# Subject weights selected by products, a rearranged start, earlier quantizer weights and three early fetch rounds

**Profiler page.** The page is one execution under the profiler, slowest core; times in us unless marked ns, Lnnn a source line. Parts: engine busy times, 40 slices in busy tenths (PEclk is TensorE's granted clock), DMA queues, the critical chain, the costliest instruction groups (busy, mean ns, idle before and its releaser), DMA issues.

```text
span 257.9 us, 4585 instructions
## 1 busy us (share of the span) xinstructions
PE 212.9 (83%) x1441; PEld 186.0 (72%) x1441; DVE 149.7 (58%) x478; ACT 118.6 (46%) x231; POOL 94.0 (36%) x108
## 2 busy tenths in 40 slices
PE   0599698989999999999999699997013889999862
PEld 0369587768999999999999499996001668888651
DVE  0964888633899544454444636756910146777762
ACT  1152124146666666666746228651000146777652
POOL 3000000377656766542024004477777771000000
PEclk9997999999999999999999779999655599999997
DMA  6989999244678999979437514576533331000011
GB/s 207 402 319 318 416 413 416 64 122 121 185 205 236 336 297 288 297 252 280 145 105 213 196 41 149 154 216 203 160 102 102 109 103 55 20 20 25 20 41 41
DMA packets 24775, 47.66 MB, mean 185 GB/s; under 512 B 4272, under 2 KB 16432, under 8 KB 24368
## 3 DMA queue, kind: packets, MB, share of 16 engines
q1 hardware_dynamic: 19104, 33.87, 36.7%
q0 software_dynamic: 4608, 13.38, 19.5%
q10 hardware_dynamic: 1040, 0.13, 0.3%
HBM read 34.78 MB, written 17.83 MB: 204 GB/s over the span
## 4 chain that ended last, share of the span: by engine, by line
PE 56%; DVE 16%; issue 9%; DMA 5%; POOL 5%; POOLq 4%; ACT 3%; SPq 1%; ACTq 1%; DVEq 0%
PE ps L473 20%; PE ps L482 10%; POOLq L317 4%; PE ps L463 4%; PE ps L535 4%; PE ps L561 4%; PE ps L520 3%; POOL xg_area L310 2%; DMA xg_area<-in_w_down 2%; PE ps L528 2%; POOL xgT_area L310 2%; DVE cond_sel L741 2%; DMA cond_w<-in_cond 1%; PE ps L369 1%; PE ps L377 1%
## 5 line engine op out<-in xcount | busy, mean ns | idle before, releaser
L473 PE MATMUL ps<-xgT_area,wt_area 128*128 x632 | 79.1, 280 | 1.3 <-ACT xgT_area L634 1.3
L473 PEld LDWEIGHTS ps<-xgT_area,wt_area 128*128 128x128 f32 x632 | 76.6, 196 | 2.6 <-issue 1.8
L295 POOL DMA_INDIRECT xg_area<-xf_rows,slot_token x48 | 45.8, 953 | 66.9 <-DMA xf_rows<-scores 43.4
L622 ACT COPY wt_area<-W 128x512 f32 x79 | 44.9, 618 | 3.5 <-issue 3.5
L482 PE MATMUL ps<-W,h 128*128 x158 | 42.1, 390 | 2.5 <-DVE h L936 2.5
L310 POOL DMA_INDIRECT xgT_area<-y_rows,fetch x24 | 23.0, 958 | 43.0 <-PE ps L473 20.1
L936 DVE TENSOR_TENSOR h<-sg,ps 128x256 f32<-128x256 f32 (+1 forms) x40 | 16.7, 417 | 37.3 <-ACT sg L639 37.2
L945 DVE TENSOR_SCALAR y_area<-ps,w_col 128x256 f32<-128x256 f32 x79 | 34.5, 479 | 5.3 <-PE ps L482 1.7
L482 PEld LDWEIGHTS ps<-W,h 128*128 128x128 f32 x158 | 27.8, 197 | 5.1 <-issue 3.0
L639 ACT ACTIVATE sg<-ps 128x256 f32<-128x256 f32 (+1 forms) x40 | 15.2, 381 | 27.8 <-PE ps L473 27.6
L634 ACT COPY xgT_area<-ps 128x512 f32<-128x512 f32 x24 | 14.1, 586 | 24.1 <-PE ps L463 24.1
(11 more groups left out here) (157 smaller groups left out, 286.4 us busy)
## 6 DMA issues: line engine op xcount, KB each, us to landing
W<-in_experts SPq DMA_DIRECT2D x8, 1536.0 KB, 14.3
y_rows<-y_area SPq DMA_DIRECT2D x39, 256.0 KB, 3.1
y_rows<-in_experts SPq DMA_DIRECT2D x16, 320.0 KB
X<-in_x SPq DMA_DIRECT2D x1, 1024.0 KB, 6.2
xf_rows<-xgT_area SPq DMA_DIRECT2D x1, 1024.0 KB, 5.5
out<-X SPq DMA_DIRECT2D x8, 128.0 KB, 1.7
W<-in_experts SPq DMA_DIRECT2D x1, 768.0 KB, 7.2
xg_area<-xf_rows,slot_token POOLq DMA_INDIRECT x48
```

The source lines that it names most:

```text
L295: nc.gpsimd.indirect_dma_start(xg[:, s % XR, t, :], None, xf_dram, bass.IndirectOffsetOnAxis(slot_token[:, 2 * s + t:2 * s + t + 1], 0)).t ...
L473: mm = T.matmul(halfbank(2 + s % 2)[:, t, c * P:(c + 1) * P], w_now[:, s % 2, t, at:at + INTER], xgT[:, bass.ds(xs[t], 1), k, :], start=(k ...
L622: ins = A.copy(w_now[:, s % 2, t, :], W[:, bass.ds(es[t], 1), 0:KD * 2 * INTER].rearrange("p a c -> p (a c)"))
```

**Timings so far.**

| what | us |
|---|---|
| median of three runs | 260.0 (259.61 to 260.02) |
| profiled execution, its time | 259.67 |
| its span in the profile | 257.9 |
| TensorE / VectorE / ScalarE / GpSimd busy | 212.9 / 149.7 / 118.6 / 94.0 |
| last conditioning matrix of layer 0 made (L742) | 15.05 to 15.47 |
| first expert product (L473) | 56.45 |
| last expert step's product (L482) | about 179 |
| second fetch (k = 5) of tile 0 issued / landed | 195.72 / 198.49 |
| first sum of tile 0 added to x (L989) | 199.87 |
| DMA rate from 20 to 45 / granted clock | 392 GB/s / 0.93 |
| granted clock from 190 to 225 | 0.76 |

**Computes.**

```python
# layer 0
xf = einsum('bct,bcd->bdt', x, cond0[subj]) + bias[subj]
s = sigmoid(xf @ gate_w.T)                  # 32 experts in 8 groups
keep the 4 groups with the largest maximum; in them the 6 best experts
w = 2.5 * s[chosen] / sum(s[chosen])
x += sum_k w_k * (silu(xf @ w11) * (xf @ w33)) @ w22 + shared(xf)
# layer 1
z = einsum('bct,bcd->bdt', x, cond1[subj])
h = relu(bitlinear(z, w_up)) ** 2           # Hadamard transform, 8-bit activations,
x += bitlinear(h, w_down)                   # ternary weights, scale = mean(abs(w))
```

**Modification.**

`EARLY` becomes 3, so k = 3 joins the tile-by-tile fetches. The load of the quantizer's weights is issued two steps earlier, and everything made from them comes two steps later. At the start, VectorE makes one-hot matrices (`own`) and TensorE selects both layers' weights and the bias with them; x is loaded on ScalarE's queue in two halves, and the constants in three parts. The gate's products stand between the transposes. The top-k masks with one operation where four did, and the routing weights' two multiplications go to GpSimd. `ranks`, `sh_mul(2)`, `base(0)` and others change places.

```diff
-EARLY = 4
+EARLY = 3
...
+        own = xgT_area[:, 0:2 * B * S].rearrange("p (h b c) -> p h b c", h=2, b=B)
...
+        smask_pad = sb("smask_pad", [P, NT, E + 8])
+        smask = smask_pad[:, :, 0:E]
...
-            sp.dma_start(cst[:, :], consts).then_inc(cst_in, 16)
             sp.dma_start(subj[:, :], subj_rows).then_inc(small_in, 16)
-            sp.dma_start(bias_s[:, :], bias).then_inc(small_in, 16)
-            sp.dma_start(cond_w[:, :, :, :], cond).then_inc(small_in, 16)
-            sp.dma_start(X[:, :, :], x).then_inc(x_in, 16)
+            sp.dma_start(cst[:, 0:C_ID], consts[:, 0:C_ID]).then_inc(cst_in, 16)
+            sp.dma_start(cond_w[:, :, :], cond).then_inc(cond_in, 16)
+            sp.dma_start(cst[:, C_ID:C_HAD], consts[:, C_ID:C_HAD]).then_inc(ident_in, 16)
...
+            sp.dma_start(cst[:, C_HAD:C_END], consts[:, C_HAD:C_END]).then_inc(had_in, 16)
...
-                if s == XSTEPS:
+                if s == XSTEPS - 2:
...
+            pool.wait_ge(wrec_ready, 1)
+            nc.gpsimd.tensor_tensor(scores[:, :, :], scores[:, :, :], chosen[:, :, :], ALU.mult).then_inc(cw_part, 1)
+            pool.wait_ge(cw_part, 1)
+            nc.gpsimd.tensor_tensor(scores[:, :, :], scores[:, :, :], wrec[:, :].unsqueeze(2).broadcast_to([P, NT, E]), ALU.mult
+                                    ).then_inc(cw_ready, 1)
...
-            pe.wait_ge(x_in, 16)
-
-            for i in range(NT):
+            def choose(i):
+
+                pe.wait_ge(own_ready, i // 4 + 1)
+                if i == 0:
+                    pe.wait_ge(cond_in, 16)
+                for n in range(2):
+                    mm = T.matmul(ps[:, 6 + i // 4, i % 4 * SELS:(i % 4 + 1) * SELS], own[:, n, i * BPT:(i + 1) * BPT, :].rearrange("p b c -> p (b c)"),
+                                  cond_w[:, n, :], start=(n == 0), stop=(n == 1))
+                mm.then_inc(sel_psum, 1)
+
+            def condition0(i):
+
+                pe.wait_ge(x_in[i // 4], 16)
                 pe.wait_ge(cond_ready, i // 2 + 1)
                 T.matmul(halfbank(i // 2)[:, i % 2, :], cond_bd[:, 0, i, :], X[:, i, :], start=True, stop=True).then_inc(rows_psum, 1)
-            pe.wait_ge(filled, 1)
...
+            def logits(q):
+                if q == 0:
+                    pe.wait_ge(gate_in, 16)
+                    pe.wait_ge(sel_kept, 1)
+                pe.wait_ge(xT_ready, q + 1)
+                for i in (2 * q, 2 * q + 1):
+                    for k in range(KD):
+                        mm = T.matmul(ps[:, 7, i * E:(i + 1) * E], xT[:, k, i * P:(i + 1) * P], gate_s[:, k, :],
+                                      start=(k == 0), stop=(k == KD - 1))
+                mm.then_inc(logits_psum, 1)
+
...
-            mm.then_inc(logits_psum, 1)
+                choose(i)
+            for i in range(4):
+                condition0(i)
+            turn_rows(0)
+            condition0(4)
+            condition0(5)
+            turn_rows(1)
+            condition0(6)
+            condition0(7)
+            logits(0)
+            turn_rows(2)
+            logits(1)
+            turn_rows(3)
+            logits(2)
+            logits(3)
+            pe.wait_ge(filled, 1)
...
             sh_gate_up(0)
             sh_gate_up(1)
-
-
-
             sh_down(0)
-            ranks()
             sh_gate_up(2)
             sh_down(1)
+            ranks()
             sh_gate_up(3)
             sh_down(2)
             sh_gate_up(4)
             pe.wait_ge(place_ready, 1)
-            invert(0)
-            invert(1)
             sh_down(3)
-            invert(2)
-            invert(3)
+            for i in range(4):
+                invert(i)
             sh_gate_up(5)
             for i in range(4, NT):
                 invert(i)
             sh_down(4)
             sh_gate_up(6)
+            sh_down(5)
             table_rows()
-            sh_down(5)
             sh_gate_up(7)
+            sh_down(6)
             pe.wait_ge(table_ready, 1)
             xs = looked_up(mybir.EngineType.PE, 1, 0, LOOKUP, XKEEP - 1)
-            sh_down(6)
             sh_down(7)
...
+            for n in range(2):
+                A.dma_start(X[:, n * 4:n * 4 + 4, :], x[:, n * 4:n * 4 + 4, :]).then_inc(x_in[n], 16)
...
+            v.wait_ge(small_in, 16)
+            link(V.tensor_copy(subj_f[:, :], subj[:, :]))
             v.wait_ge(cst_in, 16)
-            v.wait_ge(small_in, 48)
-            link(V.tensor_copy(subj_f[:, :], subj[:, :]))
-            link(V.tensor_tensor(subj_mask[:, :, :], bc(subj_f[:, :], [2], [P, NT, SUBJ]), bc(iota[:, 0:SUBJ], [1], [P, NT, SUBJ]),
-                                 ALU.is_equal))
-            link(V.tensor_tensor(bias_t[:, :, :], bc(bias_s[:, :], [1], [P, NT, SUBJ]), subj_mask[:, :, :], ALU.mult))
-            V.tensor_reduce(bias_row[:, :], bias_t[:, :, :], AX.X, ALU.add)
-
-            def spread(area):
-                return area.rearrange("p (i n s) -> p i n s", i=NT, n=SUBJ)
-
-            def condition(layer, cond_t, i0, n):
-
-                at = slice(i0, i0 + n)
-                link(V.tensor_tensor(cond_t[:, at, :, :], bc(cond_w[:, layer, :, :], [1], [P, n, SUBJ, S]),
-                                     bc(subj_mask[:, at, :], [3], [P, n, SUBJ, S]), ALU.mult))
-                link(V.tensor_reduce(cond_sel[:, layer, at, :], cond_t[:, at, :, :].rearrange("p i n s -> p i s n"), AX.X, ALU.add))
-                V.tensor_tensor(cond_bd[:, layer, at, :].rearrange("p i (j s) -> p i j s", j=BPT),
-                                bc(cond_sel[:, layer, at, :], [2], [P, n, BPT, S]),
-                                bc(bc(diag, [1], [P, n, BPT]), [3], [P, n, BPT, S]), ALU.mult).then_inc(cond_ready, 1)
-
-            for i in range(0, NT, 2):
-                condition(0, spread(xgT_area[:, 0:NT * D]), i, 2)
+            for part in range(2):
+                at = slice(part * B // 2, (part + 1) * B // 2)
+                for n in range(2):
+                    ins = V.scalar_tensor_tensor(own[:, n, at, :], bc(subj_f[:, at], [2], [P, B // 2, S]), cst[:, C_OWN + n:C_OWN + n + 1],
+                                                 bc(delta, [1], [P, B // 2, S]), ALU.is_equal, ALU.mult)
+                ins.then_inc(own_ready, 1)
+
+            def spread(layer, sel, i0):
+
+                at = slice(i0, i0 + 2)
+                V.tensor_tensor(cond_bd[:, layer, at, :].rearrange("p i (j s) -> p i j s", j=BPT), bc(sel, [2], [P, 2, BPT, S]),
+                                bc(bc(diag, [1], [P, 2, BPT]), [3], [P, 2, BPT, S]), ALU.mult).then_inc(cond_ready, 1)
+
+            def chosen_weights(n):
+                return ps[:, 6 + n, 0:4 * SELS].rearrange("p (i c) -> p i c", i=4)
+
+            for n in range(2):
+                v.wait_ge(sel_psum, 4 * n + 4)
+                spread(0, chosen_weights(n)[:, 0:2, 0:S], 4 * n)
+                V.tensor_copy(bias_row[:, 4 * n:4 * n + 4], chosen_weights(n)[:, :, 2 * S]).then_inc(bias_ready, 1)
+                spread(0, chosen_weights(n)[:, 2:4, 0:S], 4 * n + 2)
+            for n in range(2):
+                ins = V.tensor_copy(cond_sel[:, 4 * n:4 * n + 4, :], chosen_weights(n)[:, :, S:2 * S])
+            ins.then_inc(sel_kept, 1)
...
             for i in range(NT):
-                ins = V.match_replace(grep[:, i, :], gtop[:, i, :], gmax[:, i, :], -2.0)
+                ins = V.match_replace(grep[:, :, i, :], gtop[:, i, :], gmax[:, i, :].rearrange("p (a g) -> p a g", a=2), 4.0)
             link(ins)
-            link(V.tensor_scalar(gmask[:, :, :], grep[:, :, 0:GROUPS], 0.0, None, ALU.is_lt))
-            link(V.tensor_tensor(grouped(smask), grouped(scores), bc(gmask[:, :, :], [3], groups), ALU.mult))
-            link(V.tensor_scalar(gmask[:, :, :], gmask[:, :, :], 1.0, None, ALU.subtract))
+            link(V.scalar_tensor_tensor(smask.rearrange("p i (g m) -> p i g m", g=GROUPS), bc(grep[:, 0, :, :], [3], groups), 2.0, grouped(scores),
+                                        ALU.subtract, ALU.min))
             sh_mul(0)
-            link(V.tensor_tensor(grouped(smask), grouped(smask), bc(gmask[:, :, :], [3], groups), ALU.add))
 
             for i in range(NT):
-                ins = V.max(stop8[:, i, :], smask[:, i, :])
+                ins = V.max(stop8[:, i, :], smask_pad[:, i, 0:E])
             link(ins)
-            link(V.memset(stop8[:, :, TOPK:], -1.0))
+            link(V.memset(stop8[:, :, TOPK:], -9.0))
             for i in range(NT):
-                ins = V.match_replace(srep[:, i, :], stop8[:, i, :], smask[:, i, :], -2.0)
+                ins = V.match_replace(srep_pad[:, i, :], stop8[:, i, :], smask_pad[:, i, :], 4.0)
             link(ins)
-            link(V.tensor_scalar(smask[:, :, :], smask[:, :, :], 0.0, None, ALU.is_ge))
-            V.scalar_tensor_tensor(chosen[:, :, :], srep[:, :, :], 0.0, smask[:, :, :], ALU.is_lt, ALU.mult).then_inc(chosen_ready, 1)
+            V.tensor_scalar(chosen[:, :, :], srep, 2.0, None, ALU.is_gt).then_inc(chosen_ready, 1)
```

(112 more changed lines are left out.)

**After the run.** The new kernel takes 249.49 us (median of 9 runs, 249.13 to 250.75) against 260.12 us before (median of 10, 259.41 to 260.85): a ratio of 0.96 with a 95% interval of [0.958, 0.9619]. It is 10.6 us faster. The forecast was 241 us, 236 to 247.

What follows compares the result with a forecast made beforehand. Three stretches were taken to bind in turn: the start by a chain over all engines, the expert steps by TensorE, the row fetches by GpSimd's issue order. 260.0 - 5 - 6 - 9 = 240, plus 1 for restart: 241 us, range 236 to 247.

Steps and rivals of the forecast that it cites:

- the start: Up to the first weight copy, bound by a chain over all engines: that copy, at 52.08 before, comes 5 us earlier.
- The middle: Expert steps, bound by TensorE: loading the quantizer's weights two steps earlier and using them two later removes the whole 6 us.
- The end: Wait for fetched rows: eight k = 3 fetches leave GpSimd's queue ahead of tile 0; 10.4 less 1.25 gives 9 us.
- a slower restart: Last stage: an allowance of 1 us, taking the sum of 240 to the predicted 241 us.
- The last conditioned rows some 7 us earlier: Start: products replace VectorE's multiplication and reduction of 1.02 us per pair of tiles, so the last rows come 7 us earlier.
- The expert weights cannot stop this: DMA is saturated until about 45 us, well before 52.: Start: expert loads do not limit the gain, since DMA saturation ends about 45 us, before the first weight copy at 52.08.
- The order of the shared experts' products takes back about 3 us of the gain.: Start: the shared experts' products, needed on TensorE anyway, stand ahead of `ranks`; their order takes back about 3 us.
- The risk that was named: Expert steps: TensorE held at a clock near 0.76, their 94 us growing by over 20, to about 262; slower 0.02.

**Why the prediction was right about the late changes and wrong about the start.**

The kernel was forecast at 241 us and took 249.5, from 260.1. The direction was right; the time missed because one of three terms, the start, had the wrong sign.

**The main cause of the measured gain is the two late changes, and the new start gives part of it back.** The kernel before with the late changes alone, three early fetch rounds and the shifted quantizer weights, took 246.22 us, 13.3 us less than before on the same chip (259.48 us). The full change took 249.49 us, and 249.57 when repeated on another chip. The new start therefore costs about 3 us, where 5 us were to be saved: 3.3 us by these times, 2.3 by their ratios to the kernel before on each chip (0.951 and 0.96), and 2.8 at the last step's gathered transposes in the traces.

**The middle, forecast as 6 us: right.** The reason given was that VectorE waits for the quantizer's weights among the expert steps and TensorE stops with it. From the last gathered transposes to the last expert products the kernel took 52.47 us before and 46.60 us now, 5.9 less. VectorE's sum starts without a wait, and the product behind it takes 1.03 us where it took 2.07.

**The end, forecast as 9 us less 1 for a slower restart: right, without the 1.** The reason given was that GpSimd issues its fetches in program order, and eight of another round stood ahead of tile 0's own. From the last expert products to the first tile's sum the kernel took 22.52 us before and 13.85 now, 8.7 less; from there to the end it took 58.03 and 57.99. So the third fetch of each tile did not slow the last stage, as argued. The allowance of 1 us for a slower restart was for nothing.

**The start, forecast as 5 us saved: wrong.** Up to the last step's gathered transposes it took 128.36 us and not 124.88, 3.5 us more. Two steps failed, and a third was a term whose price no run shows.

- *The last conditioned rows some 7 us earlier*, since products on TensorE replace VectorE's selection of the weights. They came 2.8 us later, 20.36 against 17.56. The price of the selecting products was missing from the sum: their 32 passes took 7.07 us. They are the first work of TensorE, at about half its later pace: behind them the same conditioning product goes from 736 down to 379 ns, its weight load from 337 to 188. Before, TensorE was as slow then (conditioning products of 635 ns), but they waited for VectorE's selection, which hid it. With 16 passes instead of 32, subjects 4 to 7 left out, the rows came 2.2 to 3.1 us and the first gather 2.5 to 3.35 us earlier than in two profiles of the new kernel, and the kernel took 247.92 us. The Trainium skill, page "TensorE: Matmul & The Clock Gate", section "What's actually happening", says that a throttled clock is the default and that activity releases it; the trace agrees in the pace, while its granted clock reads 1.00 there.

- *"The expert weights cannot stop this: DMA is saturated until about 45 us, well before 52."* This took the DMA's end as a fixed time, and left out that the gather waits for a store that runs beside the loads. Six of the eight loads are issued after the rows are ready. With the rows late the DMA stood idle for over 4 us, was then full until 50 us, and the 128 KB store of the routing weights, issued at 40.10, landed after 11.79 us instead of 6.8. The first gather of token rows started at 52.73 instead of 48.56, and TensorE then waited 1.6 us for gathered rows among the expert steps, where it had not waited before. With four more experts' weights issued ahead of the wait for the rows, the idle time and those waits vanished, the first gather started at 49.16, the last gathered transposes came 2.2 us earlier, and the median was 247.44 us against 249.57 on the same chip, though two of six executions took 249.8 and 250.3. Issued 5 us earlier, the store landed at 47.2 while the loads still ran, so it shares the DMA with them rather than stands behind them. The Trainium skill, page "DMA: Bandwidth & Descriptors", section "Queues, rings and completion order", says that a DMA engine takes packets of the queues in turn; this landing agrees.

- *The order of the shared experts' products takes back about 3 us of the gain.* No gain reached the scores, so this size stays untested. The top-k is shorter: from the start of the scores' sigmoid to the end of `chosen` it takes 6.7 us against 7.9 before. But the products that rank the (token, expert) pairs now stand behind two products of the shared experts, and came at 32.6 against 30.9, and one of the additions of the shared experts' result to x (`base(0)`) now stands ahead of the work for the table of (tile, expert) pairs. From the token list to the table it took 5.2 us against 4.0. From the scores to the first weight copy the chain took 29.4 us against 29.1, though before the granted clock was 0.89 from 24 to 32 us and now 1.00: what the shorter top-k gave, the order took. With the additional loads first and these orders put back, it took 1.3 us less from the scores to the table than with the loads alone, and the kernel took 245.28 us. Its ratio of 0.9428 [0.9384, 0.9472] is not told apart from the 0.951 [0.9459, 0.9561] of the old start with the late changes: the new start can be had at no loss, and a gain is not shown.

What stays open is the size of the smaller terms in the time, since the times of one kernel spread by as much as any of them (246.34 to 251.95 us with the additional loads when first timed). Part of the spread in the start goes with the granted clock: from the scores to the token list the same chain took 22.4 us with a clock of 1.00 from 16 to 48 us (the new kernel, and with the additional loads), and 24.1 to 24.3 us in three other variants whose clock was down to 0.79 or 0.80 for 8 us of it. The store of the routing weights issued 5 us earlier, and eleven products added ahead of the selection (247.59 and 247.42 us), look faster than the new kernel, but ran on another chip, and the intervals of their ratios overlap its own.

The risk that was named, a granted clock near 0.76 through the expert steps, did not appear: it was 1.00 from 58 to 175 us.

**What to carry to other kernels.**

When selection or reshaping is moved to TensorE at the very start of a kernel, price its passes from the slow rows at the start of the trace, not from the middle; a 128-column weight load of float32 took 333 ns there against 188 later. A saturated DMA has no fixed end: look which issue of it waits for the stage that is changed, and issue enough loads ahead of that wait to bridge it. Look also for small stores beside the loads that a later stage waits for. And where one engine issues fetches in program order, the first consumer's fetches belong first; that was worth 8.7 us here.

**What the runs showed of the hardware.**

- The first passes of TensorE ran at half pace under a granted clock of 1.00. The new kernel's engines by stretch (from and to in us, its length, then the busy us of TensorE, of its weight loads, VectorE, ScalarE and GpSimd, the granted clock, the DMA's share and GB/s):

```profile
6.70:13.80 7.10, 7.04 (x33) 7.07 (x34) 2.05 (x5) 1.28 (x1) 1.87 (x3) 1.00 1.03 407
13.80:17.00 3.20, 3.14 (x12) 2.36 (x12) 1.22 (x5) 1.20 (x3) 0.00 (x0) 1.00 0.79 307
17.00:21.00 4.00, 4.00 (x32) 3.75 (x30) 1.61 (x3) 2.81 (x7) 0.00 (x0) 1.00 0.00 0
```

  The same engine's conditioning products over this time, shortest, median and longest in ns:

```profile
L376 PE MATMUL ps<-X,cond_bd x16: 379/380/736, 13.6 to 19.1; 128*128 128x256 f32 x16
```

  TensorE had been at work since 6.76 us. The pace rose near 16 us in this profile and between 17 and 18 in another of the same kernel; in the kernel before near 15.5, though its first product came at 9.26; and in the kernel with the early store, whose first product came at 7.87, between 19 and 20. So neither a fixed time nor a fixed delay fits.

- Work added ahead did not simply bring the fast pace forward: with eleven products from 0.99 us on, the next ones were fast, and the granted clock was 0.74 from 7 to 12 us and 0.50 from 12 to 16.

- In seven of the ten profiles the granted clock fell for some us between 16 and 48 us, though TensorE was at work: to a mean of 0.90 and 0.89 in the kernel before (16 to 24 and 24 to 32 us), of 0.79 from 24 to 32 in one profile of the new kernel, and not at all in its other one. What sets the time of the fall is not shown.

- A store of 128 KB in rows of 128 bytes took 6.8 us in the emptying DMA of before, 8.1 with the additional loads first, 9.6 and 10.0 where the loads ended in between, and 11.4, 11.8 and 12.2 in a full one. In nine of the ten profiles it landed about 2 us after the rate of the DMA fell, in the tenth while the loads still ran.
